# A fifth segment of each column panel turned by VectorE and ScalarE in place of a second read, with tile loads shared between two queues

### What does this kernel compute?

```python
def _L0_gnn_ref(ego_embeddings, adj, W_u, diag_u, par_u, W_i, diag_i, par_i, ln_gamma, ln_beta):
    u = par_u[0] * par_u[1] * (diag_u[:, None] * ego_u @ W_u) + ego_u
    i = par_i[0] * par_i[1] * (diag_i[:, None] * ego_i @ W_i) + ego_i
    e = jnp.concatenate([u, i], axis=0)
    h = adj @ (adj.T @ e)
    out = (h - mu) * jax.lax.rsqrt(var + LN_EPS) * ln_gamma + ln_beta + res
def _L1_gnn_ref(x, L_scaled, weight, bias):
    out = x @ weight[0] + (L_scaled @ x) @ weight[1]      # and two more Chebyshev terms, k = 2, 3
...
x = _layernorm(x + _L0_gnn_ref(x, adj, ...), axis=-1)
x = _layernorm(x + _L1_gnn_ref(x, adj, weight, bias), axis=-1)
```

### Which lines change?

Only three segments (k < 3) have tiles that are read twice. For segment k = 3 VectorE turns each of its 32x32 blocks in place of partitions (`turn_across`, one transpose of 128x2048 into a buffer that lies in `terms`), and ScalarE moves the blocks to the partition groups where they belong, in sixteen copies of 32 partitions x 512 (`spread_across`, four behind each of four PSUM copies). The third tile has a buffer of its own, also in `terms`. ScalarE issues quarters 3 and 2 of each layer-0 tile, the sync engine quarters 0 and 1. The memset of `terms` moves from early on to the end of layer 0.

```diff
-RAW = 4
+RAW = 3
+ACROSS = 3
...
+        across = terms_flat[:, 0:tile_size].rearrange("p (cc c b i) -> p cc c b i", cc=PB, c=NQ, i=Q32)
+        spread = terms_flat[:, tile_size:2 * tile_size].rearrange("p (cc b r) -> p cc b r", cc=PB, r=P)
+        turned0 = turned + [terms_flat[:, 2 * tile_size:3 * tile_size]]
...
-        TILED = NS - 1
+        TILED = ACROSS
...
             def load_layer0_tile(k, last, column):
...
-                for q in (0, 2, 1, 3):
+                for q in (0, 1):
                     sp.dma_start(raw[k][Q32 * q:Q32 * (q + 1), :]...)
...
@@ gpsimd
-            nc.gpsimd.memset(terms[:, :, H:3 * H], 0.0).then_inc(zeroed, 1)
...
+            pool.wait_ge(tile_used, TURNED + T1)
+            pool.wait_ge(spread_used, NJ + 1)
+            nc.gpsimd.memset(terms[:, :, H:3 * H], 0.0).then_inc(zeroed, 1)
...
@@ vector
+            def turn_across(slot, j):
+
+                dve.wait_ge(spread_made, j)
+                segment = panels[slot][:, SEGS[ACROSS] * SB:(SEGS[ACROSS] + 1) * SB, :]
+                nc.vector.transpose(across.rearrange("p cc c b i -> p b (cc c) i"),
+                                    segment.rearrange("p b (c i) -> p b c i", i=Q32)).then_inc(across_made, 1)
...
                 dve.wait_ge(t_ready, j)
                 if m is not None:
                     quarter_t(m)
+                turn_across(slot, j)
                 turn_low(slot, j)
...
+            def beside_group(m):
+
+                beside_panel(1, m * 2 + 2, m)
+                turn_last_tile(m)
+                beside_panel(0, m * 2 + 3, None)
+                turn_first_tiles(m + 1)
...
@@ scalar
+            def spread_across(i, j):
+
+                if i == 1:
+                    act.wait_ge(across_made, j)
+                    act.wait_ge(spread_used, j)
+                if 1 <= i <= NQ:
+                    q = i - 1
+                    for c in range(NQ):
+                        last = nc.scalar.copy(spread[Q32 * c:Q32 * (c + 1), :, :, Q32 * q:Q32 * (q + 1)],
+                                              across[Q32 * q:Q32 * (q + 1), :, c, :, :])
+                    if i == NQ:
+                        last.then_inc(spread_made, 1)
...
                 for i in range(ITEMS):
                     copy_turned(i, (j - 1) * ITEMS)
+                    spread_across(i, j)
                 keep_t(slot, j)
...
+            def load_upper(k, last, column):
+
+                if last is not None:
+                    act.wait_ge(tile_turned, last + 1 + RAW)
+                for q in (3, 2):
+                    act.dma_start(raw[k][Q32 * q:Q32 * (q + 1), :].rearrange("p (b c) -> p b c", c=P),
+                                  tile_rows[2 * SEGS[k] + 1][:, :, bass.ds(column + P * q, P)])\
+                        .then_inc(raw_loaded[k], DMA)
...
             with act.Fori(1, NJ // 2) as two:
+                for k in range(2):
+                    load_upper(k, (two - 1) * TILED + k, two * BANK)
                 layer0_panel(0, two * 2)
+                load_upper(2, (two - 1) * TILED + 2, two * BANK)
                 layer0_panel(1, two * 2 + 1)
...
@@ tensor
+            def add_h_spread(slot, cc, j, stop):
+
+                if cc == 0:
+                    pe.wait_ge(spread_made, j + 1)
+                for gg in range(2):
+                    last = nc.tensor.matmul(h_bank[SEGS[ACROSS]][H * gg:H * (gg + 1), :],
+                                            t_cols[:, slot, cc * H:(cc + 1) * H],
+                                            spread[:, cc, gg * GB:(gg + 1) * GB, :],
+                                            start=False, stop=stop, skip_group_check=True)
```

More of the change, by code:

```diff
@@ L64, in resnorm_chebyshev @@
     assert x.shape[1] == H and N % (2 * BANK) == 0 and NU % P == 0 and NG % 2 == 0 and NJ % 2 == 0
-    assert (2 * NG) % RAW == 0 and (2 * NG) % TURNED == 0 and UB % 2 == 0
+    assert (2 * NG) % TURNED == 0 and UB % 2 == 0
     with ExitStack() as ctx:
@@ L101, in resnorm_chebyshev @@
         tile_size = GB * BANK
-        raw_base = sb("raw", [P, RAW * tile_size])
+        raw_base = sb("raw", [P, 2 * SPAN * tile_size])
         turned_base = sb("turned", [P, TURNED * tile_size])
@@ L105, in resnorm_chebyshev @@
         turned = [turned_base[:, k * tile_size:(k + 1) * tile_size] for k in range(TURNED)]
+        terms_flat = terms.rearrange("p k f -> p (k f)")
+        across = terms_flat[:, 0:tile_size].rearrange("p (cc c b i) -> p cc c b i", cc=PB, c=NQ, i=Q32)
+        spread = terms_flat[:, tile_size:2 * tile_size].rearrange("p (cc b r) -> p cc b r", cc=PB, r=P)
+        turned0 = turned + [terms_flat[:, 2 * tile_size:3 * tile_size]]
         pair_size = SPAN * tile_size
@@ L166, in resnorm_chebyshev @@
         low_used = sem("low_used")
+        across_made = sem("across_made")
+        spread_made = sem("spread_made")
+        spread_used = sem("spread_used")
         t_summed = sem("t_summed")
@@ L207, in resnorm_chebyshev @@
         DOWN = [NG - 1 - k for k in range(NG)]
-        TILED = NS - 1
+        TILED = ACROSS
         ITEMS = TILED * PB
         T1 = TILED * NG
-        assert TILED == RAW and T1 % RAW == 0 and TILED // 2 * GB <= ITEMS and ITEMS % AT == 0
+        assert TILED == RAW and TILED == NS - 2 and TILED * GB == 2 * ITEMS and ITEMS % AT == 0
         sweep2 = [(g, c) for g in DOWN for c in range(NG - 1, g, -1)]
@@ L256, in free_after @@
         def free_after(u):
-            return T1 + loads[u - SLOTS][2] if u >= SLOTS else (T1 - 3, T1 - 1, None, None)[u]
+            return T1 + loads[u - SLOTS][2] if u >= SLOTS else (T1 - 2, T1 - 1, None, None)[u]
         def load_part(queue, u, q):
@@ L266, in load_part @@
                             rows_of[:, :, at_column:at_column + SPAN * P]).then_inc(pair_loaded[u % SLOTS], DMA)
+        tile_rows = adj.rearrange("(g b i) c -> g i b c", b=BANK // Q32, i=Q32)
         def by_chunk(a, width):
@@ L303, in _ @@
             seg_rows = adj.rearrange("(s b p) c -> s p b c", p=P, b=SB)
-            tile_rows = adj.rearrange("(g b i) c -> g i b c", b=BANK // Q32, i=Q32)
             def load_layer0_tile(k, last, column):
@@ L321, in load_panel @@
                     elif not first:
-                        sp.wait_ge(low_made, uses * 2 + (slot - 1))
+                        sp.wait_ge(across_made if k == ACROSS else low_made, uses * 2 + (slot - 1))
                     sp.dma_start(panels[slot][:, s * SB:(s + 1) * SB, :], seg_rows[s][:, :, bass.ds(column, PW)])\
                         .then_inc(seg_loaded[slot][s], DMA)
-                    if tiles and k in (1, 3):
+                    if k in (1, 3) and k // 2 < len(tiles):
                         load_layer0_tile(*tiles[k // 2])
@@ L332, in _ @@
                 end = sp.snap(pair * BANK)
[L333 to L338, removed]
+                load_panel(0, pair - 1, end - 2 * PW, [(2, (pair - 1) * TILED - 4, end - 2 * BANK)])
+                load_panel(1, pair - 1, end - PW, [(k, (pair - 1) * TILED + (k - TILED), end - BANK)
+                                                   for k in range(2)])
+            load_layer0_tile(2, T1 - 1 - TILED, (NG - 1) * BANK)
             for u in range(len(loads)):
@@ L342, in _ @@
                     sp.wait_ge(at_made, NJ * ITEMS)
+                    sp.wait_ge(across_made, NJ)
                 elif u == 3:
@@ L461, in turn_tile @@
                     dve.wait_ge(tile_used, last + 1 + TURNED)
-                nc.vector.transpose(turned[place].rearrange("p (c b i) -> p b c i", c=GB, i=Q32),
+                nc.vector.transpose(turned0[place].rearrange("p (c b i) -> p b c i", c=GB, i=Q32),
                                     raw[slot].rearrange("p (b c i) -> p b c i", c=GB, i=Q32))\
@@ L498, in center_xq, with beside_panel @@
                 dve.wait_ge(xq_step, g * 3 + 3)
-            def beside_panel(slot, j, m, tile, groups):
+            def beside_panel(slot, j, m):
                 dve.wait_ge(t_ready, j)
@@ L505, in beside_panel, with turn_first_tiles, turn_last_tile @@
                     quarter_t(m)
+                turn_across(slot, j)
                 turn_low(slot, j)
[L507 to L511, removed]
+            def turn_first_tiles(group):
+                for k in range(2):
+                    turn_tile(k, group * (DMA * NQ) + DMA * NQ, k, group * TILED + (k - TILED))
+            def turn_last_tile(group):
+                turn_tile(2, group * (DMA * NQ) + DMA * NQ, 2, group * TILED - 1)
+            def beside_group(m):
[3 more added lines that the diff above has]
+                turn_first_tiles(m + 1)
+            beside_panel(0, 1, None)
+            for k in range(2):
+                turn_tile(k, DMA * NQ, k, None)
             with dve.Fori(0, NG - 1 - NG // 2) as m:
-                beside_panel(1, m * 2 + 2, m, 2, m)
-                beside_panel(0, m * 2 + 3, None, 4, m)
+                beside_group(m)
             dve.wait_ge(late_loaded, DMA * 5)
@@ L548, in _ @@
             quarter_t(NG - 1)
```

(44 more changed lines are left out.)

### What does the profiler show before the change?

How to read it: one execution, slowest core, us unless ns; L and a number is a source line. 1 busy time by engine, 2 the same in 40 slices (tenths; PEclk the granted TensorE clock), 3 DMA queues, 4 the chain that set the end, 5 groups by cost and what they waited for, 6 DMA issues and landing times.

```text
span 1315.9 us, 14435 instructions
## 1 busy us (share of the span) xinstructions
PE 1182.4 (90%) x5315; PEld 510.2 (39%) x5324; DVE 884.9 (67%) x940; ACT 181.6 (14%) x353; POOL 62.4 (5%) x98
## 2 busy tenths in 40 slices
PE   4789999989999998899998999999999999778895
PEld 3334444444444444444432333334334444222221
DVE  2465667557776686578968776766566666668794
ACT  1111212111221221131010010000010000011111
POOL 0830000000000000000000000000000000011111
PEclk9989999999999999999999999999999999979898
DMA  7999999999999999969999999999999999999992
GB/s 232 246 256 259 256 277 257 280 276 269 275 266 292 262 286 260 267 138 249 322 277 317 348 337 318 310 307 291 260 254 339 314 339 310 333 315 340 349 353 64
DMA packets 414968, 371.78 MB, mean 283 GB/s; under 512 B 12892, under 2 KB 413572, under 8 KB 414932
## 3 DMA queue, kind: packets, MB, share of 16 engines
q1 hardware_dynamic: 301332, 258.33, 74.1%
q10 hardware_dynamic: 110880, 110.11, 29.2%
q0 software_dynamic: 2720, 2.86, 1.0%
HBM read 369.94 MB, written 1.31 MB: 282 GB/s over the span
## 4 chain that ended last, share of the span: by engine, by line
PE 45%; SPq 29%; DVE 12%; issue 5%; ACTq 4%; DMA 3%; ACT 1%; POOL 0%; DVEq 0%
PE bank L1029 27%; SPq L312 17%; SPq L323 11%; DVE turned L454 5%; ACTq L265 4%; PE bank L1080 4%; PE bank L889 3%; DMA shared<-in_adj 3%; PE bank L909 2%; PE bank L1042 2%; DVE xq L454 1%; PE bank L1058 1%; DVE shared L454 1%; DVE shared L474 1%; PE bank L901 1%
## 5 line engine op out<-in xcount | busy, mean ns | idle before, releaser
L1029 PE MATMUL bank<-turned,terms 128*128 128x512 f32 x680 | 303.1, 599 | 5.7 <-DVE turned L454 5.1
L889 PE MATMUL bank<-shared 128*64 128x256 f32 x1600 | 224.4, 404 | 39.5 <-DMA shared<-in_adj 39.5
L474 DVE STREAM_TRANSPOSE shared<-shared 32x512 f32<-32x512 f32 x320 | 224.8, 703 | 25.4 <-ACT t_cols L694 21.0
L454 DVE STREAM_TRANSPOSE turned<-shared 128x2048 f32<-128x2048 f32 x70 | 160.7, 2303 | 64.9 <-PE bank L1029 54.5
L454 DVE STREAM_TRANSPOSE turned<-raw 128x2048 f32<-128x2048 f32 x70 | 160.3, 2301 | 55.3 <-PE bank L1029 42.6
L462 DVE STREAM_TRANSPOSE turned<-raw 128x2048 f32<-128x2048 f32 x40 | 92.5, 2311 | 151.9 <-PE bank L928 140.8
L1029 PEld LDWEIGHTS bank<-turned,terms 128*128 128x128 f32 x680 | 127.2, 191 | 172.5 <-issue 165.8
L928 PE MATMUL bank<-turned,t_quart 128*64 128x512 f32 x320 | 170.2, 619 | 12.2 <-DVE t_quart L484 12.2
L909 PE MATMUL bank<-scratch,t_cols 128*64 128x512 f32 x320 | 171.6, 619 | 0.4 <-ACT scratch L688 0.4
L889 PEld LDWEIGHTS bank<-shared 128*64 128x64 f32 x1600 | 104.4, 141 | 129.6 <-DMA shared<-in_adj 54.5
L688 ACT COPY scratch<-bank 128x512 f32<-128x512 f32 x160 | 93.6, 586 | 273.6 <-PE bank L901 273.6
(11 more groups left out here) (134 smaller groups left out, 756.1 us busy)
## 6 DMA issues: line engine op xcount, KB each, us to landing
shared<-in_adj SPq DMA_DIRECT2D x100, 1024.0 KB, 10.8
raw<-in_adj SPq DMA_DIRECT2D x106, 512.0 KB, 10.6
raw<-in_adj ACTq DMA_DIRECT2D x106, 512.0 KB, 12.5
shared<-in_adj SPq DMA_DIRECT2D x104, 512.0 KB, 11.2
shared<-in_adj ACTq DMA_DIRECT2D x104, 512.0 KB, 12.7
raw<-in_adj SPq DMA_DIRECT2D x160, 256.0 KB, 7.9
xq<-in_x POOLq DMA_DIRECT2D x40, 32.0 KB, 7.2
out<-scratch POOLq DMA_DIRECT2D x40, 32.0 KB, 5.2
```

The costliest lines, as they stand in the source:

```text
L454: nc.vector.transpose(turned[place].rearrange("p (c b i) -> p b c i", c=GB, i=Q32), part_of[:, all_tiles[n][1] % SPAN]).then_inc(tile_turn ...
L474: last = nc.vector.transpose(low_turned[Q32 * c:Q32 * (c + 1), :, :, Q32 * q:Q32 * (q + 1)], low[Q32 * q:Q32 * (q + 1), :, :, Q32 * c:Q32 ...
L889: last = nc.tensor.matmul(t_bank[H * odd:H * (odd + 1), 0:PW], e[:, s * SB + b, :], panels[slot][:, s * SB + b, :], start=(k == 0 and b < ...
L1029: last = nc.tensor.matmul(sum_bank[parity][:, :], terms[:, c * GB + i, columns], turned[place][:, i * BANK:(i + 1) * BANK], start=(first a ...
```

### How long did it take before?

| what | value |
|---|---|
| median of 3 runs (lowest to highest) | 1314.17 us (1310.53 to 1328.26) |
| the profiled execution: its time, its span | 1317.7 us, 1315.9 us |
| busy share of PE, VectorE (DVE), ScalarE (ACT) | 90%, 67%, 14% |
| read from HBM | 369.94 MB, 282 GB/s over the span |
| chain of waits: SPq L312 (tiles), SPq L323 (segments) | 17%, 11% of the span |
| PSUM copy of a turned half, ACT L688 | 160 times, mean 586 ns |
| transpose of a layer-0 tile, DVE L462 | 40 times, mean 2311 ns |
| t_quart copy, DVE L484 | 160 times (16 for each pair of panels), mean 211 ns |
| sync-queue issue of a group of four tile quarters (L312) starts at | 300.06, 327.27, 353.96 ... 514.02, 541.16 us |

### What was expected?

Transfers and TensorE were both taken to be near layer 0's bound, DMA slightly ahead. A pair falls from 53.4 to about 50.9 us; over nine and a half pairs minus 24 us, plus 3 us: 1314 - 21 = 1293 us, range 1268 to 1325.

### Did it help?

The edit saved 2.4% of the run time.

| | before | after |
|---|---|---|
| median, 10 runs each | 1312.61 us | 1281.65 us |
| ratio, with 95% interval | | 0.9758 (0.9729 to 0.9787) |
| span of the profiled execution | 1315.9 us | 1283.1 us |
| read from HBM | 369.94 MB | 359.45 MB |
| t_cols copy that closes the last panel | 567.91 us | 532.38 us |

The end of a panel is read from ScalarE's copy into t_cols in the timeline. Before, the 4th and the 18th stand at 131.81 and 509.93 us, after at 128.95 and 481.09 us. In the profiled executions layer 0 ends 35.5 us earlier and the kernel 32.8 us earlier: the gain lies in layer 0, and 2.7 us of it is given back behind it.

The account below looks back on a forecast made before the run.

Parts of the forecast that it names:

- bytes: Layer 0: 10.5 MB of 147 MB not read; a panel's transfers fall from 26.7 us to 24.8, perhaps 24.1 us.
- TensorE's floor for a panel: Layer 0: TensorE's least time for a panel, 25.6 us before; 24.1 us after eight transposes go and two units shrink.
- ScalarE's stall: Layer-0 panels that begin with t_quart: the spread copies start 5.5 us in, costing about 2 us for each pair.
- the nine issue periods: Layer 0 before: periods between 300.06 and 541.16, from which 26.7 us a panel (534 us for 20) was estimated.
- ScalarE's issues: Layer 0: six load issues for each pair, about 0.46 us each while nothing backs up, hidden in the slack.
- the strongest way to slower: Layer 0: ScalarE's issues block, 8.61 us for four, holding TensorE some 8 us a pair; kernel about 1340 us.
- The late memset: End of layer 0: moving the memset of terms there costs perhaps 3 us.

### Why was the prediction right?

The forecast was 1293 us, with 1268 to 1325 us as its range; the measured 1281.65 us lies inside, and in the direction foretold. The gain was 31 us where 21 us were forecast. The cause was foreseen; that the size came this near is in part luck, since two terms were wrong in opposite directions.

**The main cause was named: bytes.** The prediction said that transfers bounded layer 0 slightly ahead of TensorE, and that 10.5 MB fewer shorten each pair of panels. That is the main cause of the gain: a pair went from 54.0 to 50.3 us. It is shown from both sides. With the second reads of one segment (k = 3) taken out of the kernel before, and TensorE, VectorE and ScalarE doing all that they did, the time fell from 1314.97 us to 1273.38 us. With as many reads, which nothing uses, put back into the changed kernel it rose to 1330.83 us, ratio 1.0096 against the kernel before. From 100 to 500 us the rate was 270 GB/s before and 268 GB/s after: in the change the bytes fell, and the rate did not rise. (With the fewer bytes alone it was 278 GB/s.) All that was taken off were the tiles' 512-byte packets, so whether their bytes or their number counted was not told apart. The scatter of the times points the same way. From 100 to 500 us the matmuls waited 1.1 us or less for segments in the change, in the change with all tile loads on the sync queue and in the kernel before with fewer bytes, and the measured runs of each lie 2.5 to 4.5 us apart. In the kernel before, and in the changed kernel with VectorE's transpose ahead of the t_quart copies, such waits were 21.6 and 12.8 us, and the runs lie 20 and 16 us apart. Neither TensorE's transposes nor the sharing of the loads brought the gain: with all tile loads back on the sync queue the changed kernel took 1280.63 us, and the kernel before with its loads shared was slower, ratio 1.0088 (1.0017 to 1.0159).

**The term that was mis-sized: TensorE's floor for a panel, put at 25.6 us before and 24.1 us after.** The kernel before with fewer bytes showed 23.57 us with all its transposes, and 24.38 to 25.98 us where t_quart comes first; against the mean panel of 27.0 us that is 2 to 3 us of slack in the mean, not about one. The floor was added up from eight units of 2.46 us, two low units of 1.72 us and 2.4 us for closing the panel (25.5 us, in fact). TensorE in one panel of the kernel before with fewer bytes:
```profile
303.51 0.61 PE L906 MATMUL bank<-ident,shared 128*128 128x128 f32 x4
...
305.06 0.66 PE L906 MATMUL bank<-ident,shared 128*128 128x128 f32 x4
...
307.52 0.66 PE L906 MATMUL bank<-ident,shared 128*128 128x128 f32 x4
...
323.90 1.03 PE L894 MATMUL bank<-shared 128*64 128x256 f32 x8
324.77 1.89 PE L922 MATMUL bank<-shared,t_cols 128*64 128x512 f32 x8
...
327.08 0.61 PE L906 MATMUL bank<-ident,shared 128*128 128x128 f32 x4
```
A unit does take 2.46 us (305.06 to 307.52) and the closing 2.31 us (324.77 to 327.08). But the first unit takes only 1.55 us and the last low unit 0.87 us, since the rest of its work is the closing's: about 1.8 us in the sum was not there. The shortest panel in the trace before, 23.58 us (327.02 to 350.60 us), already had that floor for a panel without t_quart.

**ScalarE's stall, put at 2 us a pair, was 3 to 4 us.** The panels took 27.04 us with t_quart and mostly 22.90 us without, 4.1 us apart, of which 3.1 us went with the stall. The reason given was right: the copies (0.616 us each, guessed at 0.55 us) wait for VectorE until 5.8 us into the panel, and ScalarE then needs 3.12 us for each unit, where 2.8 us were forecast. This is where the 3.1 us is from: with VectorE's transpose ahead of the t_quart copies, and all tile loads on the sync queue, that panel took 23.90 us and the kernel 1266.28 us. The two errors, a floor too high and a stall too small, worked against each other: 50.9 us was forecast for a pair, 50.3 us measured. The prediction does not show how 50.9 us comes out of its terms. The pair before was 54.0 us and not 53.4 us, which adds to the gain (the nine issue periods that it was taken from give 26.8 us a panel, where 26.7 us was written).

**ScalarE's issues** were put at 0.46 us each, and the strongest way to slower at 2.15 us each. Between 100 and 500 us the four before each panel with t_quart took 2.8 to 4.0 us together, 0.7 to 1.0 us each, and the two before each other panel 0.43 to 0.46 us each. They were hidden, as foretold, but for a reason not named: VectorE's chain ended later still, and the panels are as long with all tile loads on the sync queue. In the kernel before that chain does not exist, TensorE waited for the copy behind them, and there sharing was a small loss. The Trainium skill says in "DMA: Bandwidth & Descriptors", section "Issuing engines are not separate DMA queues", that loads started from several engines run on the same 16 DMA engines and that this only saves issue time. By that rule the sharing brings no bandwidth, and the runs agree: where transfers are the bound, in the kernel before, sharing gave no gain (ratio 1.0088), and in the changed kernel the rate was 274 to 279 GB/s from 100 to 500 us with the sync queue alone and 268 to 269 GB/s with two, though transfers are not the bound there.

**What the prediction left out** is the clock. In layer 0 TensorE's granted clock was 0.95 in the mean in the kernel before (37 to 568 us) and 0.98 in the changed kernel (38 to 532 us). From 560 to 562 us of the kernel before it was 0.50, the lower of its two levels (1.2 and 2.4 GHz). There TensorE had waited 4.50 us for a segment, and eight matmuls took 1.97 us where they otherwise take 1.08 us:
```profile
560.41 1.97 PE L889 MATMUL bank<-shared 128*64 128x256 f32 x8 [4.50 <-DMA shared<-in_adj]
```
No run separates this share from that of the waits.

**The late memset** was put at 3 us, and 2.7 us of layer 0's 35.5 us are lost behind it. The trace shows a delay of that size, by another way than a wait for the memset. These are two of VectorE's rows and then GpSimd's memset in the normalisation after layer 0, in the changed kernel:
```profile
561.01 0.69 DVE L426 TENSOR_REDUCE stats<-squares 128x8 f32<-128x512 f32 x1
561.73 3.22 DVE L427 TENSOR_SCALAR stats<-stats 128x8 f32<-128x8 f32 x1
```
```profile
560.56 4.36 POOL L394 MEMSET terms<- 128x5120 f32 x1 [481.12 <-PE bank L996]
```
The tensor_scalar step, 0.17 us in the kernel before, took 3.22 us and ended within 0.05 us of the memset, and it is on the chain that ended last. That makes 3.05 us. No run moved the memset by itself, so its share of the whole time was not measured.

### What carries over to other kernels?

Where transfers and an engine are both near the bound, take the engine's floor from the shortest repetition of each kind in the trace (here panels with and without t_quart), not from a sum of units: it tells how much of a saving in bytes can be cashed. When that bound is lifted, look for the engine to which the work was moved. Here ScalarE had time enough on average (56% busy from 100 to 500 us), but its chain began behind two VectorE jobs, and the order of those two was worth some 14 us (1280.63 us against 1266.28 us). Issues on an engine that also feeds TensorE were free here only while something else ended later. And look at how far the runs of one kernel lie apart: here the kernels that waited for transfers scattered several times as much as the others.

### What did the runs show of the hardware?

A ScalarE copy of 32 partitions x 512 took 616 ns, and one of 128 partitions x 512 took 622 ns. So moving the blocks to other partition groups, four copies in place of one, took four times as long as copying the same data within its partitions.

A GpSimd memset of 128x5120 float32 stretched one small VectorE tensor_scalar from 0.17 us to 3.22 us in the changed kernel and in the four experiments built on it, while in the changed kernel VectorE's tensor_tensor and tensor_reduce steps that overlap the same memset took their usual 0.69 us (at 560.29 and 561.01 us). The Trainium skill, "SBUF — State Buffer", section "Who interferes with whom", gives a rule of this shape: some tensor_scalar forms need a port pair that GpSimd also uses and are then shut out for its whole instruction, while tensor_reduce on this chip is not, and tensor_tensor only where GpSimd reads. The traces agree, 3.22 us against 0.69 us.
